# Attention steps of 512 queries by two key tiles, and row maxima in pairs of half-array matmuls

## The edit

A step now takes 512 queries by two key tiles (256 keys). All score matmuls use 128 rows of KB and QB: the remainder of the query and the rounded keys move to rows 64 to 127, the maxima and the -1 to row 0, and rows 1 to 63 are set to zero. One accumulator bank (4) is used instead of two, and bank 5 joins the short jobs' ring. The maxima come in pairs: two matmuls of 64 rows, one from rows 0 to 63 of QA and KA, one from rows 64 to 127 of QA and KB, each with another 512 keys and into another bank. They leave the remainder of the keys out of the maxima, which were made with both parts before. The maxima, their transposes and the output projections are spread by blocks of 8 steps (512 queries), and VectorE's remainder comes behind the short jobs of a step's first part.

```diff
...
-def max_jobs(bh, half):
-    return ([("max_mm", bh, half, i, c) for i in range(8) for c in range(4)]
-            + [("max_row", bh, half), ("rest",), ("rest",), ("max_turn", bh, half)])
+def max_jobs(bh, qb):
+    return ([("max_pair", bh, qb, i, c) for i in range(4) for c in range(2)]
+            + [("max_row", bh, qb), ("rest",), ("rest",), ("max_turn", bh, qb)])
...
+    for n in range(1, 32):
+        maxima += spread(max_jobs(n // 4, n % 4), 24 * (n - 1) - 8, 24 * (n - 1) + 15)
+    maxima = [x for x in maxima if x[1] not in FRONT]
...
-                banks.add(job, [6, 7])
+                banks.add(job, [5, 6, 7])
...
-            w.wait_ge(sem("av"), 2 * gs + n + 1)
-            if qc:
-                pe_of(w, ("proj", bh, 7, 0))
-            elif bh:
-                pe_of(w, ("proj", bh - 1, 15, 0))
-            act.activation(O[:, n * 512:n * 512 + 512], PS[0:65, 4 + n, :], ACT.Copy).then_inc(sem("o"), 1)
+            r = block % 2
+            w.wait_ge(sem("av"), 2 * gs + 2)
+            if block >= 2:
+                pe_of(w, ("proj", (block - 2) // 4, 4 * ((block - 2) % 4) + 3, 0))
+            act.activation(O[:, r * 512:r * 512 + 512], PS[0:65, 4, :], ACT.Copy).then_inc(sem("o"), 1)
...
+        def max_pair(bh, qb, i, c):
+            for n in range(2):
+                k, e = banks.bank["max_pair", bh, qb, i, c, n], 2 * c + n
+                pe_of(w, ("max_pair", bh, qb, i, c, n))
+                dve.tensor_reduce(mx[:, qb % 2, i, e:e + 1], PS[:, k, :], AX, ALU.max).then_inc(sem("dve_out"), 1)
...
+            run(work, LOOP[gs, 3])
+            run(work, LOOP[gs, 0])
             if not by_pool(gs):
                 low(gs)
-            for part in range(3):
-                if part == 0:
-                    run(work, LOOP[gs, 3])
-                run(work, LOOP[gs, part])
+            run(work, LOOP[gs, 1])
+            run(work, LOOP[gs, 2])
...
-            pool.memset(KB[b][64:65, :].bitcast(F32), -1.0).then_inc(sem("neg"), 1)
+            pool.memset(KB[b][0:64, :].bitcast(F32), 0.0).then_inc(sem("neg"), 1)
+            after_last("neg")
+            pool.memset(KB[b][0:1, :].bitcast(F32), -1.0).then_inc(sem("neg"), 1)
...
-            pe.matmul(PS[:, k, :], QA[bh % 3][:, q0:q0 + P], KA[b][:, c * 512:c * 512 + 512], start=True,
+            k = [bank("max_pair", bh, qb, i, c, n) for n in range(2)]
+            k0 = 2 * c * 512
+            pe.matmul(PS[:, k[0], :], QA[qs][0:64, q0:q0 + P], KA[b][0:64, k0:k0 + 512], start=True,
                       stop=True).then_inc(sem("pe_use"), 1)
+            pe.matmul(PS[:, k[1], :], QA[qs][64:128, q0:q0 + P], KB[b][64:128, k0 + 512:k0 + 1024], start=True,
+                      stop=True).then_inc(sem("pe_use"), 1)
...
             for n in range(2):
-                q0 = qc * 1024 + n * 512
-                mm = pe.matmul(PS[:, bk + n, :], KB[b][0:65, kc * P:kc * P + P], QB[qs][0:65, q0:q0 + 512], start=False,
-                               stop=True)
+                k0 = (2 * kp + n) * P
+                mm = pe.matmul(PS[:, bk + n, :], KB[b][:, k0:k0 + P], QB[qs][:, qcols], start=False, stop=True)
...
+            if first and gs:
+                w.wait_ge(sem("o"), gs // 8)
+            pe.matmul(PS[0:65, 4, :], VH[:, t, :], PH[:, h, c], start=first, stop=False)
+            pe.matmul(PS[0:65, 4, :], VL[:, t, :], PH[:, h, c], start=False, stop=False)
+            pe.matmul(PS[0:65, 4, :], VH[:, t, :], PL[:, r, c], start=False, stop=last).then_inc(sem("av"), 1)
```

More of the change, by code:

```diff
@@ L68 @@
 nx_scale 0 15; spill 1; nx_turn 0 14; squares 5; root 2 7; nx_turn 0 15; shift2 6; norm2 7; q_mm 0 0 0;
[L69 to L76, removed]
+rsqrt2 5; k_mm 0 3; q_hi 0 0 0; q_lo 0 0 0; v_mm 0 3; squares 6; max_pair 0 0 0 0; shift2 7; q_mm 0 0 1;
+max_pair 0 0 0 1; q_hi 0 0 1; q_lo 0 0 1; zero_q 0; zero_q 1; rsqrt2 6; max_pair 0 0 1 0;
+squares 7; max_pair 0 0 1 1; q_mm 0 0 2; max_pair 0 0 2 0; q_hi 0 0 2;
+q_lo 0 0 2; max_pair 0 0 2 1; rsqrt2 7; q_mm 0 0 3; max_pair 0 0 3 0;
+q_hi 0 0 3; q_lo 0 0 3; max_pair 0 0 3 1; max_row 0 0; max_pair 0 1 0 0;
+max_turn 0 0; max_pair 0 1 0 1; max_pair 0 1 1 0;
 """)
@@ L118, in pairs, with proj_jobs @@
     return [tuple(todo[i:i + n]) for i in range(0, len(todo), n)]
-def max_jobs(bh, half):
-    return ([("max_mm", bh, half, i, c) for i in range(8) for c in range(4)]
-            + [("max_row", bh, half), ("rest",), ("rest",), ("max_turn", bh, half)])
+def max_jobs(bh, qb):
+    return ([("max_pair", bh, qb, i, c) for i in range(4) for c in range(2)]
+            + [("max_row", bh, qb), ("rest",), ("rest",), ("max_turn", bh, qb)])
 def q_jobs(b, pair):
     return [(n, b, pair, c) for c in range(4) for n in ("q_mm", "q_hi", "q_lo")]
-def proj_jobs(bh, qc):
-    return [("proj", bh, 8 * qc + i) for i in range(8)]
+def proj_jobs(bh, qb):
+    return [("proj", bh, 4 * qb + i) for i in range(4)]
 def norm_jobs(b):
@@ L166, in loop_order @@
     slots = {(gs, part): [] for gs in range(NGS) for part in range(4)}
-    later = max_jobs(0, 1)
+    maxima = []
+    for n in range(1, 32):
+        maxima += spread(max_jobs(n // 4, n % 4), 24 * (n - 1) - 8, 24 * (n - 1) + 15)
+    maxima = [x for x in maxima if x[1] not in FRONT]
     for bh in range(8):
[L169 to L174, removed]
+        todo = [(max(at - 96 * bh, 0), j) for at, j in maxima if at < 96 * bh + 96]
+        maxima = maxima[len(todo):]
+        for qb in range(3):
+            todo += spread(proj_jobs(bh, qb), 24 * qb + 31, min(24 * qb + 54, 95))
         if bh > 0:
-            todo += spread(proj_jobs(bh - 1, 1), 8, 46)
+            todo += spread(proj_jobs(bh - 1, 3), 7, 30)
         if bh in (1, 3, 5):
@@ L215, in tail_order @@
     norm = norm_jobs(1)
-    last = [x for j, p in enumerate(proj_jobs(7, 1)) for x in (norm[j], p)] + norm[8:]
+    last = [x for j, p in enumerate(proj_jobs(7, 3)) for x in (norm[j], p)] + norm[4:]
     side = [(-2, 9, last),
@@ L343, in _build @@
     VL = sb("VL", [P, NB * NT, 65], F32R, c=c3)
-    mx = sb("mx", [P, 2, 8, 4], c=c3)
-    m16 = sb("m16", [P, 2, 8], c=c3)
-    mT = sb("mT", [8, 2, P], F32R, c=c3)
+    mx = sb("mx", [P, 2, 4, 4], c=c3)
+    m16 = sb("m16", [P, 2, 4], c=c3)
+    mT = sb("mT", [4, 2, P], F32R, c=c3)
     rz = sb("rz", [P, 2, 1], c=c3)
@@ L512, in keys_free @@
         w.wait_ge(sem("qk"), 4 * NSTEP)
-        pe_of(w, ("max_mm", 3, 1, 7, 3, 0))
+        pe_of(w, ("max_pair", 3, 3, 3, 1, 1))
     def scattered(b, r):
@@ L556, in spill, with max_turn @@
             sp.dma_start(tokens(x1d, b), x[:, b * NT:b * NT + NT, :]).then_inc(sem(f"d_spill{b}"), 16)
-        def max_turn(bh, half):
-            s, qs = half, bh % 3
-            out_of(w, ("max_turn", bh, half, 0))
+        def max_turn(bh, qb):
+            s, qs = qb % 2, bh % 3
+            out_of(w, ("max_turn", bh, qb, 0))
             q_free(w, bh)
-            sp.dma_start(QB[qs][64:65, half * 1024:half * 1024 + 1024].bitcast(F32),
-                         mT[:, s, :].bitcast(F32)).then_inc(sem(f"d_m{half}"), 16)
+            w.wait_ge(sem("qz"), qs + 1)
+            sp.dma_start(QB[qs][0:1, qb * 512:qb * 512 + 512].bitcast(F32),
+                         mT[:, s, :].bitcast(F32)).then_inc(sem(f"d_m{s}"), 16)
         def load_w(ex):
@@ L775, in exp, with o_out @@
             act.activation(PH[:, gs % 4, :], PT[:, gs % 2, :], ACT.Copy).then_inc(sem("pt_h"), 1)
[L777 to L780, removed]
+        def o_out(gs):
+            block, kp = divmod(gs, 8)
+            if kp < 7:
                 return
-            w.wait_ge(sem("av"), 2 * gs + n + 1)
-            if qc:
-                pe_of(w, ("proj", bh, 7, 0))
-            elif bh:
-                pe_of(w, ("proj", bh - 1, 15, 0))
-            act.activation(O[:, n * 512:n * 512 + 512], PS[0:65, 4 + n, :], ACT.Copy).then_inc(sem("o"), 1)
+            r = block % 2
[3 more added lines that the diff above has]
+            act.activation(O[:, r * 512:r * 512 + 512], PS[0:65, 4, :], ACT.Copy).then_inc(sem("o"), 1)
         def norm(b, i):
@@ L912, in _ @@
                     exp(gs + 1)
-                if part and gs >= 2:
-                    o_out(gs - 2, part - 1)
+                if part == 2 and gs >= 2:
+                    o_out(gs - 2)
                 run(work, LOOP[gs, part])
-        for gs in range(NGS - 2, NGS):
-            o_out(gs, 0)
-            o_out(gs, 1)
+        o_out(NGS - 1)
         for s in range(-2, NTL + 2):
@@ L1154, in q_lo, with max_row, max_turn @@
                 q_free(w, bh)
-                dve.tensor_tensor(QB[bh % 3][0:64, cols], qst[r, :], qaf[bh % 3][r, cols],
+                dve.tensor_tensor(QB[bh % 3][64:128, cols], qst[r, :], qaf[bh % 3][r, cols],
                                   ALU.subtract).then_inc(sem("ql"), 1)
[L1158 to L1172, removed]
+        def max_pair(bh, qb, i, c):
[3 more added lines that the diff above has]
```

(74 more changed lines are left out.)

## What the kernel has to compute

```python
Q = (nx @ Wq.T).reshape(B, S, H, dk).transpose(0, 2, 1, 3)   # B=2, S=2048, H=4, dk=64
Kc = nx @ Wkc.T
Vc = nx @ Wvc.T
scores = jnp.einsum('bhsd,btd->bhst', Q, Kc) * scale
attn = jax.nn.softmax(scores, axis=-1)
out = jnp.einsum('bhst,btd->bhsd', attn, Vc)
out = out.transpose(0, 2, 1, 3).reshape(B, S, d) @ Wo.T
X = X + out
```

## Where the time went without the edit

| | before |
|---|---|
| median time | 1483.47 us |
| the profiled execution's own time | 1477.88 us |
| its span | 1475.7 us |
| TensorE matmuls busy | 1313.8 us (89%) |
| TensorE weight loads busy | 927.4 us (63%) |
| VectorE busy | 1069.2 us (72%) |
| ScalarE busy | 891.0 us (60%) |
| GpSimd busy | 383.7 us (26%) |

### Its profile

One profiled execution on the slowest core, in us unless ns is written; L12 is line 12 of the kernel. 1 busy time (PEld: TensorE's weight loads), 2 busy tenths in 40 slices (PEclk: granted clock), 3 DMA queues, 4 the chain that ended last, 5 costly groups with the idle time before them and its releaser, 6 DMA issues.

```text
span 1475.7 us, 19322 instructions
## 1 busy us (share of the span) xinstructions
PE 1313.8 (89%) x6008; PEld 927.4 (63%) x6008; DVE 1069.2 (72%) x2143; ACT 891.0 (60%) x1450; POOL 383.7 (26%) x282
## 2 busy tenths in 40 slices
PE   4775787999999999999999999999977998889995
PEld 3334545666666666676666666666655987777774
DVE  4857977877878776787877777777945955436768
ACT  2345555767767756666786766666748764445552
POOL 0443331112211222211112211111272004323346
PEclk9998887999999999999999999999988999999998
DMA  5001017100000000000000000000021424445635
GB/s 193 1 1 58 1 57 247 39 1 1 1 1 1 1 1 1 1 1 1 1 1 1 1 18 26 1 1 0 23 93 33 144 83 140 140 129 156 196 110 154
DMA packets 56418, 75.82 MB, mean 51 GB/s; under 512 B 8383, under 2 KB 48063, under 8 KB 56064
## 3 DMA queue, kind: packets, MB, share of 16 engines
q1 hardware_dynamic: 36030, 46.29, 9.5%
q0 software_dynamic: 6144, 16.79, 3.7%
q10 hardware_dynamic: 14146, 11.52, 2.3%
HBM read 37.27 MB, written 37.22 MB: 50 GB/s over the span
## 4 chain that ended last, share of the span: by engine, by line
PE 62%; DVE 18%; ACT 7%; issue 6%; POOL 3%; DMA 1%; another core or an unknown queue 1%; ACTq 1%; POOLq 0%; SPq 0%; DVEq 0%
PE PS L1804 9%; PE PS L1751 6%; PE PS L1702 6%; PE PS L1753 6%; PE PS L1734 6%; PE PS L1752 6%; PE PS L1737 6%; DVE mx L1161 5%; PE PS L1830 4%; DVE PL L1191 4%; PE PS L1715 3%; PE PS L1788 2%; PE PS L1688 2%; PE PS L1817 1%; POOL y L1536 1%
## 5 line engine op out<-in xcount | busy, mean ns | idle before, releaser
L1161 DVE TENSOR_REDUCE mx<-PS 128x1 f32<-128x512 f32 x512 | 344.6, 687 | 108.9 <-PE PS L1702 107.6
L770 ACT ACTIVATE PT<-PS 128x1024 f32<-128x1024 f32 x256 | 262.5, 1026 | 238.4 <-PE PS L1737 220.9
L1516 POOL TENSOR_TENSOR PL<-PT,PH 128x1024 fp32r<-128x1024 f32 x61 | 145.6, 2387 | 556.0 <-ACT PH L775 426.4
L775 ACT ACTIVATE PH<-PT 128x1024 fp32r<-128x1024 f32 x256 | 271.3, 1060 | 8.1
L1191 DVE TENSOR_TENSOR PL<-PT,PH 128x1024 fp32r<-128x1024 f32 x195 | 238.6, 1224 | 46.2 <-ACT PH L775 38.3
L1751 PE MATMUL PS<-PH,VH 128*65 128x512 f32 x512 | 222.1, 434 | 2.8 <-ACT O L787 2.0
L1753 PE MATMUL PS<-PL,VH 128*65 128x512 f32 x512 | 203.6, 398 | 0.0
L1752 PE MATMUL PS<-PH,VL 128*65 128x512 f32 x512 | 203.1, 397 | 0.0
L1702 PE MATMUL PS<-KA,Q 128*128 128x512 f32 x384 | 162.3, 435 | 22.2 <-DVE mx L1161 15.7
L1734 PE MATMUL PS<-Q,KA 128*128 128x512 f32 x384 | 129.4, 419 | 10.5 <-ACT PT L770 8.1
L1737 PE MATMUL PS<-Q,KB 65*128 65x512 f32 x384 | 123.1, 402 | 0.0
(11 more groups left out here) (239 smaller groups left out, 2487.2 us busy)
## 6 DMA issues: line engine op xcount, KB each, us to landing
xbuf<-xT SPq DMA_DIRECT2D x26, 384.0 KB, 4.4
xg<-xbuf SPq DMA_DIRECT2D x78, 128.0 KB
ybuf<-yo ACTq DMA_DIRECT2D x78, 128.0 KB
nxT<-in_wexp SPq DMA_DIRECT2D x9, 768.0 KB, 4.4
x<-in_x SPq DMA_DIRECT2D x8, 512.0 KB, 11.5
x_scratch<-x SPq DMA_DIRECT2D x2, 2048.0 KB, 7.4
nxT<-x_scratch SPq DMA_DIRECT2D x32, 128.0 KB
out<-X SPq DMA_DIRECT2D x32, 128.0 KB
```

What stands on the lines that cost most here:

```text
L770: act.activation(PT[:, gs % 2, :], PS[:, bk:bk + 2, :].rearrange("p a n -> p (a n)"), ACT.Exp, scale=0.125).then_inc(sem("pt"), 1)
L775: act.activation(PH[:, gs % 4, :], PT[:, gs % 2, :], ACT.Copy).then_inc(sem("pt_h"), 1)
L1161: dve.tensor_reduce(mx[:, half, i, c:c + 1], PS[:, k, :], AX, ALU.max).then_inc(sem("dve_out"), 1)
L1516: pool.tensor_tensor(PL[:, gs % 3, :], PT[:, gs % 2, :], phf[:, gs % 4, :], ALU.subtract).then_inc(sem("pl_g"), 1)
```

## A guess before measuring

TensorE was taken to bound the attention loop. From 1483 us: pairs -29, third bank -18, fewer reductions before the loop -6, single accumulator bank +5, giving 1435 us, range 1395 to 1520.

## Measured

New time over old: 1.0275, so slower.

The changed kernel takes 1525.84 us (median, 1519.95 to 1529.97); the kernel before takes 1485.15 us in the runs beside it. The ratio is 1.0275, 95% interval 1.0252 to 1.0298: slower, where 1435 us was forecast and 1395 to 1520 given as the range.

The account below looks back on a forecast made before the run.

Parts of the forecast that it names:

- the other terms: Outside the pairs: short jobs' three banks -18 us, ten fewer reductions before the loop -6 us, one accumulator bank +5 us.
- Changing from the whole array to halves and back keeps half the saving, -29 us.: Maxima pairs in the loop: side by side each saves 0.23 us, 56 us in all; exposed weight loads leave half, -29 us.
- The way to the slower side, about 1520 us,: Loop pairs: shape changes wait for matmuls and expose loads, +0.47 us in 245 pairs, half hidden; slower by over 0.5%: 0.32.
- Three banks take 18 us of the waits for reductions away.: Short jobs in the loop get three banks instead of two; some 18 us of TensorE's reduction and weight-load waits should go.
- Ten reductions fewer before the loop, 6 us.: Before the loop: 22 reductions instead of 32, at 687 ns each, of which 6 us was counted as saved.
- One accumulator bank costs 5 us.: Next block's first value matmul waits for ScalarE's copy, 0.15 us in each of 32 blocks, 5 us lost.
- TensorE as the bound of the loop: Attention loop: TensorE busy 99.46 us between 600 and 700 us, VectorE 77.10, ScalarE 66.95; only TensorE's step time counts.

## Review

### Why the prediction was wrong

The forecast was 1435 us, and the kernel takes 1525.84. No single cause carries the 41 us over before. The half-array pairs and two side effects of the new blocks cost 57 us together, and the rest of the change gives 16 back. Taken off one after the other, the jobs bunched at the end of each head, the largest, gave 28.5 us (1525.8 to 1497.4), the copy of the maxima that stood behind the clearing of `xbuf` 11.9 us (to 1485.5), and the half-array pairs 17.0 us (to 1468.5), where the kernel before took 1484 in the runs beside it. Taken off alone, the three gave 28.5, 17.8 and 22.9 us, so the split among them is good to some 6 us.

This accounts for the distance from 1435 as well. The pairs were put at 29 us saved and cost 17, which is 46; the two side effects, 28.5 and 11.9, had no term in the sum; and the other terms, 19 us saved in all, came out as 16. That is 89 of the 91 us.

- **"Changing from the whole array to halves and back keeps half the saving, -29 us."** This step failed in sign, and was the largest term of the sum (half of the 56 us would be 28). Two half matmuls do start together, which saves the 0.23 us from one matmul's start to the next; but the weight load at each change of shape starts 0.32 us after the matmul ahead, where it otherwise starts with it. A pair with its neighbours takes 1.04 us, two whole-array matmuls in its place 0.92. With the maxima back on the whole array and nothing else changed, the kernel took 1502.93 us, 22.9 us less; in the loop without the bunched jobs and the late copy, 17.0 us less. The price of both changes of shape, with both matmuls in the upper half so that nothing runs side by side, was 52.0 us in 256 pairs, 0.20 us each. No run had shown the half that the forecast kept.
- **The way to the slower side, about 1520 us,** had this mechanism, a matmul in flight that must end first, but at 0.47 us net a pair, halved; it is 0.07 to 0.09 (17.0 and 22.9 us by 256). That it ends within 6 us of the measured time is luck: it put the pairs at 57 us, where they cost 17 to 23, and left out the bunched jobs and the late copy, which cost 40 us together.
- **"Three banks take 18 us of the waits for reductions away."** Wrong as the change has them: a pair needs two banks at once, and the new spacing put three pairs in a row at each of 7 new heads. TensorE waited 1.40 and 0.84 us at most of these places, and the granted clock averaged 0.83 over 10 us there, with matmuls 0.42 us apart for 0.23. Its direct waits for reductions rose from 17.9 to 26.0 us. With those jobs spread over the last step the waits fell to 10.7 us, the clock held 1.00, and the kernel took 1497.37 us, 28.5 us less. Even with whole-array maxima and both side effects mended, the direct waits were 13.7 us, 4 below before and not 18, and those of the weight loads 31.7 against 42.0; whether the third bank did this was not tested. The prediction read the number of banks and not the order of the short jobs where one head ends and the next begins, which the diff changed and the old code for leftovers then bunched.
- **The start of the loop was not looked at.** That the second block's maxima are now due 8 steps into the loop was in the diff, and that their copy is issued by the engine that had just begun 28.65 us of other issues was in the kernel. TensorE waited 8.71 us once and started again at 1.2 GHz. Clearing later took 17.8 us off the changed kernel, and 11.9 us off the one with its leftovers spread.
- **"Ten reductions fewer before the loop, 6 us."** Right: the first score matmul came at 224.7 us, not 231.6.
- **"One accumulator bank costs 5 us."** Too much: TensorE's wait for ScalarE's copy was 2.3 us in the loop against 2.0 before.
- **TensorE as the bound of the loop** fits: with whole-array maxima and both waits mended its busy time fell from 1327.7 to 1297.0 us and its waits with it, and the span from 1517.5 to 1466.4, while VectorE's busy time stayed within 6 us (1077.7 and 1072.2).

### What to carry to other kernels

Price a half-array matmul by the two changes of shape around it: here 0.34 us in a full stream, against 0.23 us saved, so one pair between whole-array matmuls does not pay; more work of one shape per change is what could, which was not tried. When blocks get smaller, look again at everything that is due at a block's start, and at the queue that its copy stands in. Look at the places where leftover jobs are put together: a short burst costs its wait, and here mostly the clock behind it as well.

### What the runs showed of the hardware

- Two matmuls of 64 rows in different halves, into different banks, started within 0.01 us of each other, and each took 0.49 us against 0.39 for a whole-array one in the stream.
- A weight load for another shape of the array was held until 0.32 us after the start of the matmul ahead, 0.08 us before its recorded end. A load for the same shape, 64 rows behind 64 rows into the same half, was not (0.08 us after the start). Both changes of shape together took 0.34 us in a full stream (1.26 against 0.92 us).
- Waits of 1.40 and 0.84 us, with three pairs among them, were followed by some 3 us at 1.2 GHz; the changed kernel shows this at all 7 places in the loop where one head ends and the next begins, once behind waits of 2.78 and 0.85 us. With whole-array maxima the waits were some 1.3 and 0.65 us at most of these places, and the clock fell at 4 of the 7. The kernel before waited 0.35 us at the one near 440 us, and its stretch from 440 to 450 us shows a granted clock of 1.00.
- The 26 copies of 384 KB that clear `xbuf` held SyncE's queue for 28.65 us, 1.1 us each. A 2 KB copy behind them was issued 11 us after its data were ready, and TensorE waited 8.71 us for it.
